# Context and output weights of an attention projection as high and low fp32r parts, spread over three slots

**Profile.** How to read it: one execution, slowest core, us unless ns; L and a number is a source line. 1 busy time by engine, 2 the same in 40 slices (tenths; PEclk the granted TensorE clock), 3 DMA queues, 4 the chain that set the end, 5 groups by cost and what they waited for, 6 DMA issues and landing times.

```text
span 521.1 us, 9743 instructions
## 1 busy us (share of the span) xinstructions
PE 456.2 (88%) x3074; PEld 341.0 (65%) x3074; DVE 361.7 (69%) x620; ACT 282.2 (54%) x434; POOL 193.9 (37%) x159
## 2 busy tenths in 40 slices
PE   2998999977999998899887889998879999999870
PEld 2967788754776766567665666676667767767630
DVE  6488875756887788848697887487768636965610
ACT  2732332515676677455776665476656537676610
POOL 2111759311254533333324254342443443343321
PEclk9999999988999999999998999998989999999995
DMA  7915854849746439975778758858754433454343
GB/s 273 393 33 139 182 185 130 293 148 224 167 69 181 83 78 312 206 183 103 143 225 235 219 119 138 235 96 208 199 122 82 85 51 71 65 87 76 43 59 40
DMA packets 31877, 77.92 MB, mean 150 GB/s; under 512 B 4048, under 2 KB 11728, under 8 KB 28912
## 3 DMA queue, kind: packets, MB, share of 16 engines
q0 software_dynamic: 11856, 27.27, 29.3%
q1 hardware_dynamic: 18864, 45.92, 28.2%
q10 hardware_dynamic: 1104, 4.06, 3.6%
HBM read 54.04 MB, written 23.07 MB: 148 GB/s over the span
## 4 chain that ended last, share of the span: by engine, by line
PE 50%; DMA 24%; DVE 10%; issue 6%; ACT 4%; ACTq 1%; POOL 1%; DVEq 1%; SPq 0%; POOLq 0%
DMA out<-ysb,tab 19%; PE psum L1167 15%; PE psum L1157 12%; PE psum L1120 3%; PE psum L1309 3%; DVE wsplit L965 3%; PE psum L1187 3%; PE psum L1208 2%; PE psum L1192 2%; PE psum L1297 2%; DMA out<-xn 2%; PE psum L1175 2%; PE psum L1104 1%; PE psum L1274 1%; DMA xn<-x 1%
## 5 line engine op out<-in xcount | busy, mean ns | idle before, releaser
L1167 PE MATMUL psum<-wsplit,xgT 128*128 x564 | 158.3, 420 | 21.2 <-DVE wsplit L965 21.2
L487 POOL DMA_INDIRECT out<-ysb,tab x47 | 83.4, 1774 | 199.8 <-ACT ysb L631 114.5
L1167 PEld LDWEIGHTS psum<-wsplit,xgT 128*128 128x128 f32 x564 | 103.2, 196 | 41.5 <-issue 24.5
L1157 PE MATMUL psum<-wsplit,zT 128*128 (+1 forms) x330 | 91.4, 413 | 8.2 <-issue 4.4
L477 POOL DMA_INDIRECT xg<-xn_rows,tab x47 | 60.7, 1291 | 41.6 <-PE psum L1208 21.7
L1157 PEld LDWEIGHTS psum<-wsplit,zT 128*128 128x128 f32 x330 | 59.7, 191 | 24.1 <-issue 13.1
L631 ACT ACTIVATE ysb<-psum,tab 128x512 f32<-128x512 f32 x47 | 32.3, 686 | 76.9 <-PE psum L1157 59.5
L950 DVE TENSOR_REDUCE negm<-psum 128x4 f32<-128x512 f32 x64 | 59.3, 953 | 20.7 <-PE psum L1192 20.6
L1018 DVE TENSOR_TENSOR plo<-xn,phi 128x1536 f16<-128x1536 f32 x32 | 56.3, 1758 | 14.8 <-ACT phi L684 12.7
L960 DVE TENSOR_TENSOR xgT<-psum,xgT 128x512 fp32r<-128x512 f32 x47 | 32.3, 688 | 45.1 <-ACT xgT L602 44.6
L678 ACT ACTIVATE xn<-psum 128x1536 f32<-128x1536 f32 x32 | 46.3, 1446 | 22.7 <-PE psum L1282 14.4
(11 more groups left out here) (190 smaller groups left out, 713.3 us busy)
## 6 DMA issues: line engine op xcount, KB each, us to landing
wraw<-wexp SPq DMA_DIRECT2D x17, 1024.0 KB, 6.8
wraw<-wexp SPq DMA_DIRECT2D x17, 512.0 KB, 3.7
q_parts<-stage SPq DMA_DIRECT2D x16, 192.0 KB
xn<-x SPq DMA_DIRECT2D x4, 512.0 KB, 5.2
xn_rows<-xn SPq DMA_DIRECT2D x8, 256.0 KB, 7.9
ctxs<-x SPq DMA_DIRECT2D x8, 256.0 KB, 4.4
out<-ysb SPq DMA_DIRECT2D x8, 256.0 KB, 3.3
out<-xn POOLq DMA_DIRECT2D x8, 256.0 KB, 4.4
```

What stands on the lines that cost most here:

```text
L487: nc.gpsimd.indirect_dma_start(out=out, out_offset=rows_of(s), in_=ysb[:, par, :], in_offset=None, compute_op=ALU.add).then_inc(y_out[par] ...
L1157: last = MM(dst, lhs(a, k), split_weights(place, w, c), start=m == 0, stop=m == len(products) - 1)
L1167: last = MM(bank(GUB[par]), xgT[:, par, a, k, :], split_weights(place, w, k * 512), start=k == 0 and a == w == 0, stop=k == KD - 1 and a = ...
```

**Old kernel.**

- time, median of 3 runs: 526.55 us (524.01 to 527.64)
- the profiled execution: 522.84 us, its span 521.1 us
- TensorE matmul busy: 456.2 us (88%)
- VectorE busy: 361.7 us (69%)
- ScalarE busy: 282.2 us (54%)
- granted TensorE clock, mean: 0.972
- chain that ended last: PE 50%, DMA 24%, DVE 10%, issue 6%, ACT 4%
- of it, adds of `ysb` into `out`: 19% of the span
- of it, matmuls of line 1309 (`project_out`): 3%

**Reference program.**

```python
xn = layernorm(x)                       # x: 4 x 256 x 512, fp32
ctx = softmax(mask(q @ k.T) * 16**-0.5) @ v     # 32 heads of 16, 8 groups of keys and values
att = ctx @ Wo + bo                     # 256 x 512 by 512 x 512, for each of 4 batches
scores = sigmoid(xn @ gate_w.T) + bias  # 4 of 16 experts for each of 1024 tokens
ffn = sum over the chosen experts of (silu(xn @ Wg.T) * (xn @ Wu.T) * weight) @ Wd.T
ffn = ffn + silu(xn @ Sg.T) * (xn @ Su.T) @ Sd.T        # the shared expert
out = x + att + ffn
```

**Patch.**

- The fp32 product of context and `Wo` becomes three fp32r products of high and low parts. ScalarE makes the high part of `Wo` in slot j = 8 of batch 0, VectorE the low part in slots 10 and 11. The low part of the context is a new VectorE instruction for each `qt` of each batch.
- In batches 1 to 3, the first transpose goes to PSUM bank GUB[1] in slot 0; the second to GUB[0] in slot 1, with the product of the first; the product of the second moves to slot 2. Gate and up products of slots 1 and 2 wait for the bank.
- `wqk_sb`, `stage` and `wo_sb`, used in the opening, share their memory with the new buffers; `beside` takes what lay in `wqk_sb` later.
- The loads of packed q and k of batch 1, and of `Wo`, are issued earlier in the queue.

```diff
@@ -105,12 +106,17 @@
 
 
         wsplit = sb("wsplit", [P, 2, 2, WCOLS], F32R)
-        wqk_sb = sb("wqk_sb", [P, KD, (H + G) * HD], F32)
-        wo_sb = sb("wo_sb", [P, KD, D], F32)
         bo_sb = sb("bo_sb", [P, D], F32)
         ebias_sb = sb("ebias_sb", [P, NE], F32)
 
-        stage = sb("stage", [P, 2 * QF * T], F32)
+        at_first = ctx.enter_context(ExitStack())
+        wqk_sb, stage, wo_sb = (at_first.enter_context(nc.sbuf_tensor(name, shape, F32)) for name, shape in
+                                (("wqk_sb", [P, KD, (H + G) * HD]), ("stage", [P, 2 * QF * T]), ("wo_sb", [P, KD, D])))
+        at_first.close()
+        beside = sb("beside", [P, G * T // 2 + 2 * FI], F32)
+        ctxT_one = sb("ctxT_one", [P, 2, KD, P], F32R)
+        wo_high_part = sb("wo_high_part", [P, KD, D], F32R)
+        wo_low_part = sb("wo_low_part", [P, KD, D], F32R)
         parts = stage[:, 0:3 * QF * T // 2].bitcast(BF16).rearrange("p (c f t) -> p c f t", c=3, f=QF)
         q_pack = sb("q_pack", [P, H, T], BF16)
         k_pack = sb("k_pack", [P, G, T], BF16)
...
@@ -156,7 +162,8 @@
         ctxs = sb("ctxs", [P, QT, D], F32)
         base = ctxs
 
-        ctxT = stage[:, 0:QT * D].rearrange("p (a k n) -> p a k n", a=QT, k=KD)
+        def ctxT(b, qt):
+            return xgT[:, qt] if b == B - 1 else ctxT_one[:, :, :, :]
 
         stats = sb("stats", [P, NT, 6], F32)
         mv = sb("mv", [P, NT, 2], F32)
...
@@ -199,10 +206,10 @@
                      .rearrange("p (k t n) -> p k t n", k=TOPK, t=NT))
 
         q_packs = (q_pack[:, :, :], xT[:, :, :].rearrange("p k n -> p (k n)").bitcast(BF16).rearrange("p (h t) -> p h t", h=H))
-        k_packs = (k_pack[:, :, :], wqk_sb[:, :, :].rearrange("p k n -> p (k n)")[:, 0:G * T // 2].bitcast(BF16)
+        k_packs = (k_pack[:, :, :], beside[:, 0:G * T // 2].bitcast(BF16)
                    .rearrange("p (g t) -> p g t", g=G))
 
-        zf = (wqk_sb[:, :, :].rearrange("p k n -> p (k n)")[:, G * T // 2:G * T // 2 + 2 * FI]
+        zf = (beside[:, G * T // 2:G * T // 2 + 2 * FI]
               .rearrange("p (a k n) -> p a k n", a=2, k=FK))
         val = vg_sb[:, :, 0:G * HD].rearrange("p t (g d) -> p t g d", g=G)
         val_part = [v_pack[:, :, :, c * HD:(c + 1) * HD] for c in range(3)]
...
@@ -370,15 +377,18 @@
             sp.wait_ge(xs_low, NT)
             for e in range(2, NE):
                 load(0, e)
-                if e in (2, 3):
-                    for i in range(3 * e - 6, 3 * e - 3):
+                if e == 2:
+                    for i in range(3):
                         pack_one(sp, i, 1)
-                if e == 5:
+                if e == 3:
                     sp.wait_ge(table_ps, 2)
                     sp.dma_start(wo_sb[:, :, :], wo).then_inc(wo_in, 16)
                 if e > 2:
                     announce(1, e - 2)
                 announce(0, e)
+                if e == 2:
+                    for i in range(3, 6):
+                        pack_one(sp, i, 1)
                 if e > 2:
                     load(1, e - 1)
             announce(1, NE - 2)
...
@@ -685,7 +695,9 @@
 
             def context_evac(b, qt, source):
                     act.wait_ge(ct_ps, QT * b + qt + 1)
-                    S(ctxT[:, qt, :, :], bank(source).rearrange("p (k n) -> p k n", k=KD), ACT.Copy).then_inc(ct_sb, 1)
+                    if qt and b < B - 1:
+                        act.wait_ge(wo_ps, QT * b + 1)
+                    S(ctxT(b, qt)[:, 0, :, :], bank(source).rearrange("p (k n) -> p k n", k=KD), ACT.Copy).then_inc(ct_sb, 1)
 
             def sequence(b, last, ahead):
                 for g in range(G):
...
@@ -706,15 +718,20 @@
                             tanh(NT + s, par)
                         ahead = number, first_in(s + 2) if s + 2 < NSLOT else None
                         if b and j == 0:
-                            context_evac(b - 1, 0, PV)
+                            context_evac(b - 1, 0, GUB[1])
+                        if b and j == 1:
+                            context_evac(b - 1, 1, GUB[0])
                         if s >= 2:
                             y_evac(s - 2)
-                        if b and j == 0:
-                            context_evac(b - 1, 1, PV)
                         if j == BESIDE[g][0]:
                             high16(b, g)
                         if 0 < s < NSLOT:
                             down_high(here)
+                        if b == 0 and j == WO_AT:
+                            act.wait_ge(wo_in, 16)
+                            for half in range(2):
+                                S(wo_high_part[:, KD // 2 * half:KD // 2 * (half + 1), :], wo_sb[:, KD // 2 * half:KD // 2 * (half + 1), :],
+                                  ACT.Copy).then_inc(wo_high, 1)
                         if 0 < b < B - 1 and j < 6:
                             pack_one(act, j, b + 1)
                 if last:
...
@@ -1032,6 +1049,17 @@
                                 ALU.mult).then_inc(ctx_done, 1)
                 dve.wait_ge(ctx_done, i + 1)
 
+            def wo_low_half(half):
+                dve.wait_ge(wo_high, half + 1)
+                k = slice(KD // 2 * half, KD // 2 * (half + 1))
+                V.tensor_tensor(wo_low_part[:, k, :], wo_sb[:, k, :], wo_high_part[:, k, :].bitcast(F32),
+                                ALU.subtract).then_inc(wo_low, 1)
+
+            def context_low(b, qt, source):
+                dve.wait_ge(ct_sb, QT * b + qt + 1)
+                V.tensor_tensor(ctxT(b, qt)[:, 1, :, :], bank(source).rearrange("p (k n) -> p k n", k=KD),
+                                ctxT(b, qt)[:, 0, :, :].bitcast(F32), ALU.subtract).then_inc(ct_low, 1)
+
             def attention_out(b, qt, source):
                 dve.wait_ge(wo_ps, QT * b + qt + 1)
                 if qt == 0:
...
@@ -1045,10 +1073,10 @@
                         before, here, number = ahead
                         if s + 1 < NSLOT:
                             x_low(s + 1, 1 - j % 2)
+                        if not first and g:
+                            context(b, g - 1)
                         if b and j == 2:
                             attention_out(b - 1, 1, PV)
-                        if not first and g:
-                            context(b, g - 1)
                         if first and not (last and g >= 4):
                             maxima(G * b + (g + 4), (g + 4) % G)
                         if s:
...
@@ -1061,13 +1089,20 @@
                             gated(NT + s, j % 2)
                         if b and j == 1:
                             attention_out(b - 1, 0, PV)
+                            context_low(b - 1, 1, GUB[0])
                         ahead = here, number, first_in(s + 2) if s + 2 < NSLOT else None
+                        if b and j == 0:
+                            context_low(b - 1, 0, GUB[1])
                         if first:
                             if g and len(BESIDE[g]) == 1:
                                 context(b, g - 1)
                             low16(b, g)
+                        if b == 0 and j - SPS + 2 in (0, 1):
+                            wo_low_half(j - SPS + 2)
                 context(b, G - 1)
                 if last:
+                    for qt in range(QT):
+                        context_low(b, qt, qt)
                     for qt in range(QT):
                         attention_out(b, qt, WO[qt])
                 return ahead
...
@@ -1305,8 +1340,10 @@
                 last.then_inc(ct_ps, 1)
 
             def project_out(b, qt, to):
-                for k in range(KD):
-                    last = MM(bank(to), ctxT[:, qt, k, :], wo_sb[:, k, :], start=k == 0, stop=k == KD - 1)
+                pe.wait_ge(ct_low, QT * b + qt + 1)
+                products = [(k, a, w) for k in range(KD) for a, w in ((0, 0), (0, 1), (1, 0))]
+                for m, (k, a, w) in enumerate(products):
+                    last = MM(bank(to), ctxT(b, qt)[:, a, k, :], (wo_high_part, wo_low_part)[w][:, k, :], start=m == 0, stop=m == len(products) - 1)
                 last.then_inc(wo_ps, 1)
 
             def output_projection(b):
...
@@ -1315,7 +1352,6 @@
                 for qt in range(QT):
                     context_transpose(b, qt, qt)
                 for qt in range(QT):
-                    pe.wait_ge(ct_sb, QT * b + qt + 1)
                     project_out(b, qt, WO[qt])
 
             pe.wait_ge(v_ready, 1)
...
@@ -1334,6 +1370,8 @@
                             rows_transpose(s + 1, 1 - par, 8 * SPS * b + 16 * ((j + 1) // 2 + 1))
                         if s < NSLOT:
                             place, number = expert[s]
+                            if b and j in (1, 2):
+                                pe.wait_ge(ct_low, QT * (b - 1) + j)
                             pe.wait_ge(w_low[0], 2 * number)
                             pe.wait_ge(xt_sb, s + 1)
                             gate_up_half(par, place, 0)
...
@@ -1342,6 +1380,9 @@
```

(20 more changed lines are left out.)

**Predicted.** TensorE was taken to bound the kernel where the change acts, the line of adds after about 437 us. 3.9 + 0.6 - 2.0 - 1.0 gave 1.5 us saved: 525.0 us, range 519 to 531.

**After the run.** The kernel now needs 0.74% more time.

The changed kernel takes 528.73 us (median of 8 runs, 527.17 to 531.28) beside 524.38 us before (median of 8): ratio 1.0074, 95% interval 1.0043 to 1.0106. It is slower by 0.7%, where 525.0 us, a small gain on 526.55, had been forecast. The profiled execution took 527.93 us, its span 526.2 (before 521.1). A ratio here is estimated over the executions free of a slower state that some of them show, and is not the quotient of the two medians beside it.

What follows compares the result with a forecast made beforehand.

Steps and rivals of the forecast that it cites:

- What bounds the kernel: Slots 0 to 2 of batches 1 to 3: TensorE on the chain; after about 437 us the line of adds.
- The cheaper product: Six context and output weight products before 437 us: 0.65 us saved each, 3.9 us together; the last two save nothing.
- The wait for the context's low part: Gate and up products of slots 1 and 2 wait on VectorE: a quarter of 4.1 us, 1.0 us lost.
- The strongest way to the other side: VectorE delivers context low parts late at batch starts, some 2 us at six waits: 533 us; slower by over 1%, 0.16.
- The split of the output weights: Last slots of batch 0: two VectorE instructions of 1.22 us, with 2 us of the 2.4 counted as lost.
- Shorter waits from spreading over three slots: Products over three slots spare TensorE short waits for evacuations of the one bank: about 0.6 us saved in all.

Runs made afterwards that it cites:

- placement alone: Changed kernel's banks, slots, buffers and loads, but one fp32 product and no low parts of context or output weights: 526.77 us, ratio 0.9999.
- both edits: Changed kernel with the first context transpose back in bank PV and the low part of the output weights left out: 523.23 us, ratio 0.9931.

**Why the prediction was wrong.**

**Main cause.** A gain of 1.5 us was forecast, and the kernel lost time: 528.73 us lies inside the stated 519 to 531, on the wrong side of before. The changed kernel is slower by 0.74% because gate and up products of slot 1 of batches 1 to 3 now need a PSUM bank that VectorE frees late. The first context transpose lies in that bank until VectorE has made the context's low part, and that instruction stood behind the weight splits and the gated product of its slot. TensorE waited 4.83, 1.42 and 1.50 us for it, 7.7 us, where it had waited 2.50, 0 and 0 us before. Behind the longest wait the clock granted fell to 0.5 (1.2 GHz) and the next twelve products took 5.37 us for 3.11. With only this transpose put back in the old bank, the kernel took 523.72 us beside 525.19 of before (ratio 0.9971, against 1.0074 of the full change).

**What bounds the kernel: right.** The forecast read that TensorE bounds the kernel where the change acts and the line of adds does after 437 us. After the change the line of adds takes over at 441 us, and the last batch's products, though they waited 3.15 us for the low part, were ready at 512.5 us, ahead of the adds of attention at 513.67.

**The cheaper product: right.** 0.65 us a product was forecast. The chain shows 3.43 us before (3.70 once) and 2.74 to 2.76 after, which for six products is 4.0 us. After the change all six stand on the chain; before, five did, and the sixth, the first of batch 2, lay beside a stretch of ScalarE and VectorE. The Trainium skill, "FP8 and Floating Point Precision", section "TensorE Precision Notes", says that a true fp32 product is four passes through the array; the three left would be 2.57 us by that estimate, and the trace has 2.76.

**The wait for the context's low part: this step failed.** The forecast counted a quarter of six times 0.69 us, 1.0 us, with the argument that TensorE has a down product and a transpose to do in between. It priced the duration of the instruction and not its place in VectorE's order. What stood ahead of it (a down split 1.2 us, two gate and up splits 2.35 us, the two steps of a gated product 0.8 us) decided the wait. What the clock would do behind a longer wait was no term of the sum. Before the change TensorE waited only for the weight splits; now also for what came behind them. The wait grew by 5.2 us in all (0.43 of it because the second transpose was no longer done inside the wait of batch 1), with 2.3 us more for the clock in batch 1. Moving the low part ahead of the weight splits, with nothing else changed, cut the wait from 4.83 to 3.53 us in batch 1 and removed those in batches 2 and 3 (525.4 us, ratio 1.0022). The Trainium skill, "TensorE: Matmul & The Clock Gate", section "Architectural detail: the array is 16× 32×32, not 1× 128×128", says that VectorE works strictly first in, first out; the trace agrees, as the input lay ready from 210.89 us and the instruction ran at 215.82.

With the measured sizes in the sum, the products save 4.0 us, and the split of the output weights (below) costs 1.1, the longer waits 5.2 and the clock 2.3: 4.6 us slower, beside a span that grew by 5.1.

**The strongest way to the other side: right mechanism, too large.** It was named as VectorE delivering the low parts after TensorE wants the banks, 2 us at each of six waits, 533 us. (Six times 2 us on the forecast's own other terms, 524.0 us, would be 536.) It happened at three of the six, in slot 1 alone: in slot 2 of batch 1 the low part was done at 227.06 us and the bank wanted at 228.32.

**The split of the output weights: about half of what was counted.** 2.0 us of 2.4 were counted. From `ysb` of slot 8 to that of slot 10, which is the work of slots 10 to 12, the lag behind the trace of before grew by 1.14 to 1.16 us in the four traces that have the split, whether the clock fell in slot 11 (two of them) or held. It grew by 0.69 and 0.72 us in the two traces without the split, whose clock fell, and by 0.02 us with no low parts and no fall. So the split by itself costs 1.1 us, and on top of the fall 0.4. Its first instruction delays weight splits that TensorE waits for. Its second, at 206.25 us, fell into a pause that VectorE had there anyway (its timeline around the same instruction, before and then after):

```profile
207.50 1.88 DVE L950 TENSOR_REDUCE negm<-psum 128x4 f32<-128x512 f32 x2 [1.13 <-PE psum L1192]
```

```profile
209.19 1.88 DVE L967 TENSOR_REDUCE negm<-psum 128x4 f32<-128x512 f32 x2
```

The row that the forecast leaned on, 2.36 us of splits from 210.76 us, lies in slot 0 of batch 1; in the last slots of batch 0 the chain of before holds such splits for 1.23 us each at 194.92 and 202.32 us, so the reading stands. The split did not lengthen the wait in slot 1: that was 4.81 us with the low part of the output weights left out.

**Shorter waits from spreading over three slots: this did not come.** 0.6 us was counted. With the new banks, slots and loads but the old fp32 product and no low parts, the ratio was 0.9999. The second transpose had been done inside a wait and now stands beside it, 0.43 us in batch 1.

**The account of the first stretch**, from `ysb` of slot 8 to that of slot 12, where the profiled execution loses 4.37 us. It takes in slot 11, the last of batch 0, and slots 0 to 2 of batch 1:

| | us |
|---|---|
| longer wait in slot 1 of batch 1 (4.83 - 2.50) | +2.33 |
| low clock in the twelve products behind it (5.37 - 3.11) | +2.26 |
| low clock in slot 11 of batch 0 (4.69 - 3.09) | +1.60 |
| two cheaper products (5.50 - 6.86) | -1.36 |
| shorter wait for the splits in slot 0 of batch 1 (0.16 - 0.65) | -0.49 |
| sum | +4.34 |

The third row is not a loss beside that of the split of the output weights. With the last it makes 1.11 us, and the traces whose clock held lost the same 1.15 us to the split alone: while TensorE was slow, VectorE was late anyway.

**What stays open.** In slot 11 of batch 0, behind a wait of 2.2 us that every trace has, the clock fell in four of eight traces (the changed kernel, the bank put back, the output weights' low part left out, and both) and held in the other four, that of before among them. Nothing in these runs ties it to the change: two of the traces in which it held run the changed kernel's code up to there. The growth and shrinking of the lag in slots 16 to 31, by up to 4.4 us, lies where adds and gathers stand on the chain, and was not looked into.

**What to carry to other kernels.**

A new instruction on an engine that isn't the bottleneck is priced by its place in that engine's order and by who waits for it, not by its duration: list what stands ahead of it when its input is ready, here 4.9 us for an instruction of 0.69. Before a scratch result is put into a buffer that the bottleneck engine needs next, ask which engine frees it and how late. And a wait of TensorE costs more than itself, since its work afterwards may run at half clock.

**What the runs showed of the hardware.**

A fall of the granted clock followed waits of TensorE but not each one. Behind the wait in slot 1 of batch 1 it held after 2.50 us (before) and 2.92 us (placement alone), and fell after 2.92 and 2.93 us (both edits; the bank put back), 3.53 and 4.8 us. So the length of a wait near 2.9 us didn't decide it in these traces. The two that fell there had also had a fall in slot 11 of batch 0, and the one that held had not; whether that matters was not tried. With the wait filled by 44 transposes of an identity, 4.97 us of useless work, the clock stayed at 1.00 and the work behind it took 3.09 us in place of 5.37. The Trainium skill, "TensorE: Matmul & The Clock Gate", section "HAM oscillation — how this bites in real kernels", tells of the same: a pause of TensorE brings the low clock back for the burst behind it. The waits of 3.53 and 4.8 us agree with it.
